# Two of 128 gathered columns fetched row by row from SyncE, and three gather groups carried over a turn's end

### What does this kernel compute?

```python
x = x + gnn0(layernorm(x), adj)              # graph attention, 4 edge kinds
x = x + ffn0(layernorm(x))                   # product-key memory, below
x = x + gnn1(layernorm(x), adj)              # 8-head masked attention and MLP
x = x + ffn1(layernorm(x))                   # slices and a two-way state-space mixer

def ffn0(x):                                 # HEADS = 8, TOPK = 16
    q = (x @ Wq).reshape(b, n, HEADS, DIM) * DIM ** (-0.5)
    kv_scores, indices = _pk(x, Wq_pk, pk_keys)   # 16 best of 16,384 keys, for each token and head
    ind = indices + offsets[None, None, :, None]
    k = einsum('bnhk,bnhkd->bnhd', kv_scores, keys_table[ind])
    v = einsum('bnhk,bnhkd->bnhd', kv_scores, values_table[ind])
    ...                                      # causal attention of q, k, v, times Wo
```

### Which lines change?

The last two of the 128 columns are no longer gathered by GpSimd. At a turn's start TensorE transposes their 2 x 128 indices out of `chosen`, VectorE multiplies them by 1,024 into byte offsets, and SyncE loads them into registers, 32 at a time, and issues one DMA of 1 KB for each row, 256 in a turn, into a buffer of its own, `rows`. SyncE waits for all carried groups to be summed before it writes `rows`, and for all rows to have landed before the turn ends. TensorE takes the last two matmuls of the last group from `rows`. Three groups are carried over the turn's end instead of two, so GpSimd issues ten gathers for the carried groups where it issued eight.

```diff
--- before.py
+++ after.py
@@ -27,6 +27,7 @@
 F32 = mybir.dt.float32
 I32 = mybir.dt.int32
 U32 = mybir.dt.uint32
+U8 = mybir.dt.uint8
 ALU = mybir.AluOpType
 ACT = mybir.ActivationFunctionType
 AX = mybir.AxisListType
@@ -65,13 +66,16 @@
 G_LAG = 3
 SLOTS = 2 * HEADS * GROUPS
 EARLY = 6
-CARRIED = 2
+CARRIED = 3
 IN_TURN = HEADS * GROUPS - CARRIED
 DIAGS, DIAG_AHEAD = 4, 6
 JUNK = 4
 FOLD_KEYS, FOLD = 6, 14
 FINAL, FINAL_SLOTS = 36, 5
 VECTOR_HEADS = ()
+BY_ROW = 2
+LOAD = 32
+ROW_BYTES = 4 * ROW
 
 
 PARAMS = [
@@ -115,6 +119,7 @@
 SIGNALS = """
 cols_in keys_in load_done const_done fold_row fold_mm fold_keys fold_out
 vector_steps scalar_steps
+row_ps row_idx row_in
 early_idx hand_idx hand_w hand_h2T hand_kv
 a_x_in a_adj_in a_var a_rstd a_h a_hT_ps a_hTa a_scores a_alpha a_p a_pT_ps a_pT a_o a_h2
 a_h2T_ps a_h2T a_sim_ps a_sims a_wdiff a_wexp
@@ -185,6 +190,8 @@
     m.idx_a = sb("idx_a", [128, HEADS * TOPK], U32)
     m.idx_g = sb("idx_g", [128, HEADS * TOPK], U32)
     m.idx_l = sb("idx_l", [128, CARRIED * GROUP], U32)
+    m.row_idx = sb("row_idx", [BY_ROW, 128], U32)
+    m.rows = sb("rows", [128, BY_ROW, ROW])
     m.w_a = sb("w_a", [128, HEADS * TOPK])
     m.w_g = sb("w_g", [128, HEADS * TOPK])
     m.kv_g = sb("kv_g", [128, HEADS, ROW])
@@ -349,8 +356,10 @@
     def gathered_by(graph, n):
 
 
-        per_turn = HEADS * GROUPS // RING
-        return (graph * per_turn + n // RING + 1) * (16 * GROUP)
+        short = BY_ROW if n % RING == RING - 1 else 0
+        per_turn = HEADS * TOPK // RING - short
+        so_far = (n // RING + 1) * GROUP - (short if n == HEADS * GROUPS - 1 else 0)
+        return (graph * per_turn + so_far) * 16
 
 
     c_at = {(9 * k) // 4: k for k in range(26)}
@@ -368,16 +377,38 @@
                 sp.dma_start(m.factors[:, KEY_COLS:], dram["factors"][:, KEY_COLS:]).then_inc(s["load_done"], 16)
             if do_c:
                 sp.dma_start(m.cadj[:, :], dram["adj"][c]).then_inc(s["c_adj_in"], 16)
+
+            def fetch_rows(column, part):
+
+                tokens = slice(part * LOAD, (part + 1) * LOAD)
+                _, found = nc.values_load_multi_w_load_instructions(
+                    m.row_idx[column:column + 1, tokens], engines=[mybir.EngineType.SP],
+                    min_val=0, max_val=(HEADS * NK_HEAD - 1) * ROW_BYTES, skip_runtime_bounds_check_because="two key numbers and a head number")
+                for j, at in enumerate(found):
+                    token = part * LOAD + j
+                    sp.dma_start(m.rows[token:token + 1, column, :].bitcast(U8),
+                                 dram["table_bytes"][:, bass.ds(at, ROW_BYTES)])\
+                        .then_inc(s["row_in"], 16)
+
+            if do_g:
+                sp.wait_ge(s["row_idx"], 1)
+                if do_c:
+                    sp.wait_ge(s["g_carried"], CARRIED)
+                for column in range(BY_ROW):
+                    for part in range(128 // LOAD):
+                        fetch_rows(column, part)
             if do_d:
                 sp.wait_ge(s["d_out"], 1)
                 sp.dma_start(dram["out"][d], m.dout[:, :]).then_inc(s["d_stored"], 16)
                 sp.wait_ge(s["d_stored"], 16)
+            if do_g:
+                sp.wait_ge(s["row_in"], 16 * 128 * BY_ROW)
 
         @block.gpsimd
         def _(pool):
             def gather(n, columns):
 
-                for k in range(GROUP):
+                for k in range(GROUP - (BY_ROW if n == HEADS * GROUPS - 1 else 0)):
                     pool.indirect_dma_start(
                         out=m.ring[:, n % RING, k, :], out_offset=None, in_=dram["table"],
                         in_offset=bass.IndirectOffsetOnAxis(ap=columns[:, k:k + 1], axis=0),
@@ -444,8 +475,10 @@
             def sum_group(h, r, n):
 
                 for k in range(GROUP):
+                    at = k - (GROUP - BY_ROW)
+                    by_row = n == HEADS * GROUPS - 1 and at >= 0
                     last = pe.matmul(m.G0[:, 0:ROW], m.diag[:, groups_before(h, r) % DIAGS, k, :],
-                                     m.ring[:, n % RING, k, :],
+                                     m.rows[:, at, :] if by_row else m.ring[:, n % RING, k, :],
                                      start=(r == 0 and k == 0), stop=(r == GROUPS - 1 and k == GROUP - 1))
                 return last
 
@@ -656,6 +689,9 @@
                                          start=(q == 0), stop=(q == KC - 1))
                     last.then_inc(s["d_f_ps"], 1)
 
+            if do_g:
+                transpose(m.A0[0:BY_ROW, 0:128], m.chosen[:, HEADS - 1, TOPK - BY_ROW:], 128)\
+                    .then_inc(s["row_ps"], 1)
             if do_c:
 
                 for n in range(IN_TURN, HEADS * GROUPS):
@@ -1278,6 +1314,9 @@
                 dve.wait_ge(s["hand_h2T"], 1)
             if do_g:
                 step(dve.tensor_copy(m.hand_g[:, :, :], m.hand_a[:, :, :]))
+            if do_g:
+                dve.wait_ge(s["row_ps"], 1)
+                dve.tensor_scalar(m.row_idx[:, :], m.A0[0:BY_ROW, 0:128], float(ROW_BYTES), None, ALU.mult).then_inc(s["row_idx"], 1)
             for slot in range(SLOTS):
                 if do_a:
                     stage_a(slot)
@@ -1296,7 +1335,8 @@
 
 
 def two_layers(nc, x, adj, table, params, factors, out, graphs=B):
-    dram = {"x": x, "adj": adj, "table": table, "params": params, "factors": factors, "out": out}
+    dram = {"x": x, "adj": adj, "table": table, "params": params, "factors": factors, "out": out,
+            "table_bytes": table.rearrange("r c -> (r c)").unsqueeze(0).bitcast(U8)}
     with ExitStack() as ctx:
         m = lay_out_memory(nc, ctx)
         s = {name: ctx.enter_context(nc.semaphore(name)) for name in SIGNALS}
```

### Where does the old version spend its time?

The page is one execution under the profiler, slowest core; times in us unless marked ns, Lnnn a source line. Parts: engine busy times, 40 slices in busy tenths (PEclk is TensorE's granted clock), DMA queues, the critical chain, the costliest instruction groups (busy, mean ns, idle before and its releaser), DMA issues. The chain is left out here.

```text
span 10574.2 us, 147419 instructions
## 1 busy us (share of the span) xinstructions
PE 8004.0 (76%) x39744; PEld 6199.8 (59%) x39744; DVE 5639.8 (53%) x35342; ACT 5376.5 (51%) x16589; POOL 7843.6 (74%) x8211
## 2 busy tenths in 40 slices
PE   5777777777777777777777777777777777777777
PEld 3555655566556556555565565565655655655555
DVE  5545545555555455555554554555555645545542
ACT  3455555555555555555555455555555554555553
POOL 5777777777777777777777777777777777777773
PEclk7888888888888888888888888888888887888887
DMA  3333333333333333333333333333333333333331
GB/s 110 106 106 106 105 106 106 105 106 105 105 106 105 106 106 105 106 106 105 106 105 106 105 105 106 106 105 106 105 105 106 105 106 106 105 106 106 105 106 47
DMA packets 431000, 1102.58 MB, mean 104 GB/s; under 512 B 135360, under 2 KB 168128, under 8 KB 430336
## 3 DMA queue, kind: packets, MB, share of 16 engines
q0 software_dynamic: 393216, 1074.27, 35.3%
q1 hardware_dynamic: 37312, 24.28, 0.8%
HBM read 1093.81 MB, written 4.19 MB: 104 GB/s over the span
## 5 line engine op out<-in xcount | busy, mean ns | idle before, releaser
L381 POOL DMA_INDIRECT ring<-table,idx_g x7656 | 7330.1, 957 | 2359.4 <-issue 2295.1
L447 PE MATMUL G<-ring,diag 128*128 128x256 f32 x16384 | 4921.9, 454 | 1570.2 <-DMA ring<-table,idx_g 1109.5
L447 PEld LDWEIGHTS G<-ring,diag 128*128 128x128 f32 x16384 | 3552.3, 226 | 2635.2 <-DMA ring<-table,idx_g 1360.5
L759 ACT ACTIVATE diag<-ident,w_g 128x128 f32<-128x128 f32 x8192 | 2586.2, 390 | 1032.8 <-PE G L447 1028.2
L1056 DVE SCALAR_TENSOR_TENSOR junk<-iota,posf,ci 128x54 f32<-128x54 f32 x7680 | 1557.4, 269 | 11.2
L1056 DVE DVE_READ_ACCUMULATOR junk<-iota,posf,ci 128x1 f32 x7680 | 607.6, 79 | 0.0
L1272 DVE COPY idx_g<-idx_a 128x128 uint32<-128x128 uint32 x64 | 15.8, 246 | 1105.9 <-issue 1059.2
L381 POOL DMA_INDIRECT ring<-table,idx_l x512 | 485.3, 948 | 156.1 <-issue 138.8
L973 DVE FIND_INDEX8 topi<-top,sims 128x8 uint32<-128x128 f32 x2048 | 554.6, 281 | 0.0
L970 DVE MAX8 top<-sims 128x8 f32<-128x128 f32 x2048 | 483.8, 276 | 8.6 <-ACT sims L705 6.2
L775 ACT ACTIVATE catt<-catt,cnm 128x128 f32<-128x128 f32 x1024 | 394.8, 387 | 180.6 <-DVE cnm L1139 178.6
(11 more groups left out here) (250 smaller groups left out, 11638.0 us busy)
## 6 DMA issues: line engine op xcount, KB each, us to landing
ring<-table,idx_g POOLq DMA_INDIRECT x7656
ring<-table,idx_l POOLq DMA_INDIRECT x512
params_sb<-params SPq DMA_DIRECT2D x1, 6010.0 KB, 17.7
ax<-x SPq DMA_DIRECT2D x64, 64.0 KB, 2.7
aadj<-adj SPq DMA_DIRECT2D x64, 64.0 KB, 2.6
cadj<-adj SPq DMA_DIRECT2D x64, 64.0 KB
out<-dres SPq DMA_DIRECT2D x64, 64.0 KB
ring<-factors SPq DMA_DIRECT2D x1, 1024.0 KB, 8.0
```

The costliest lines, as they stand in the source:

```text
L381: pool.indirect_dma_start(out=m.ring[:, n % RING, k, :], out_offset=None, in_=dram["table"], in_offset=bass.IndirectOffsetOnAxis(ap=column ...
L447: last = pe.matmul(m.G0[:, 0:ROW], m.diag[:, groups_before(h, r) % DIAGS, k, :], m.ring[:, n % RING, k, :], start=(r == 0 and k == 0), sto ...
L759: last = act.activation(m.diag[:, before % DIAGS, k, :], m.ident[:, :], ACT.Copy, scale=m.w_g[:, at:at + 1])
```

### How long did it take before?

| | |
|---|---|
| time, median of 3 | 10550.07 us (10545.92 to 10552.24) |
| profiled execution: time, span | 10576.1 us, 10574.2 us |
| GpSimd (POOL) busy | 7843.6 us (74%) |
| TensorE (PE) matmul busy | 8004.0 us (76%) |
| VectorE (DVE) busy | 5639.8 us (53%) |
| ScalarE (ACT) busy | 5376.5 us (51%) |
| DMA engines' mean share, software queue | 35.3% |
| granted TensorE clock, mean | 0.847 |

### What happened to the run time?

Change in run time: -1.7%.

| | before | after |
|---|---|---|
| time, median of 4 | 10549.02 us (10545.92 to 10552.24) | 10372.17 us (10362.03 to 10376.27) |
| ratio after / before | | 0.9831 (95% interval 0.9814 to 0.9848) |
| profiled execution's span | 10574.2 us | 10360.3 us |
| GpSimd gathers | 8192 | 8064 |
| mean granted TensorE clock | 0.847 | 0.861 |

The change is faster by 177 us. The median lies 3 us outside the forecast range, whose low end was 10375 us; 161 us had been forecast. The profiled execution of before took 10576.1 us, 27 us more than the median of its four runs, and that of after 10 us less than its median, so the spans differ by 214 us; the medians are what counts.

The account below looks back on a forecast made before the run. The prediction took GpSimd's gathers as the bound: 128 fewer at 1.26 us save 161 us, with the added work on SyncE, TensorE and VectorE fitting, so 10550 - 161 = 10389 us; predicted 10390 us, range 10375 to 10950.

Parts of the forecast that it names:

- What bounds the kernel: GpSimd's in-loop gathers set the pace: 128 gathers of 1.26 us make a turn of about 161 us.
- The gathers taken away: On GpSimd, 2 of 128 gathers fewer in each of 64 turns: 64 x 2 x 1.26 = 161 us gained.
- The turn's end: Eight carried gathers cover the barrier; new indices arrive at 5242.25, before the first new gather at 5243.64; no gain counted.
- the third carried group: Ten gathers carried over the turn's end last 12.6 us; no gain for this entered the sum.
- these 38 us: GpSimd's total in-loop wait for indices, 38 us in the profile before; named but not in the sum.
- SyncE fits: SyncE's 256 row transfers per turn, about 0.5 us a row, 128 us, fit some 148 us; GpSimd keeps the pace.
- a window of 148 us: SyncE's time for rows in a turn of 158.5 us, 0.575 us a row after landing is paid.
- The start: SyncE may begin rows when the third carried group is summed, about 16 us after the first carried gather began.
- TensorE's transpose and VectorE's multiplication: Instructions added on TensorE and VectorE lie in those engines' idle time; no cost in the sum.
- The other side of the forecast: SyncE becomes the bound: 256 rows take 166 us, a turn about 177 us, about 11,550 us; slower given 0.34.

### Why was the prediction right in its direction and too small in its size?

**What bounds the kernel: right.** GpSimd issues its gathers one after another at 1.25 us, and the time falls with their number. With three groups carried in both, 126 gathers in a turn instead of 128 took the mean turn from 161.01 to 158.58 us: 2.43 us for two gathers.

**The gathers taken away: right.** The forecast was 161 us for 128 gathers. The kernel before with three groups carried took 0.9977 of its time, the whole change 0.9831; the difference is 154 us, with some 20 us of room either way. Without any row transfer, 126 gathers in a turn instead of 128 were worth 157 us (10363.52 us against 10520.45, three groups carried in both).

**The turn's end: wrong, and this is the step that put the time outside the range.** The forecast said that the eight gathers carried over a turn's end cover the barrier, because in the one turn it read the indices came 1.4 us before they were needed. It priced the third carried group at nothing. But that turn was one with TensorE's granted clock at full speed in the last sum. In 44 of 63 turn ends the clock stood at or near 0.50 there; the sum took 3.78 us in their median instead of 1.99, the indices were ready 1.8 us later, and in 39 of 63 GpSimd waited more than 0.1 us beyond its usual 0.30. The waits of the kernel before had the sign of it: 38.1 us for the index copy in 42 waits, of which 42 x 0.30 = 12.6 us is the usual gap between gathers and 25.5 us real loss. The forecast named these 38 us and left them out of its sum. Carrying three groups with all 128 columns still on GpSimd took 10520.45 us against 10543.39 for the kernel before, taken beside it: 23 us. With that term the forecast would have been about 10549 - 161 - 25 = 10363 us, 9 us below the measured 10372.17. That the time fell just outside the range rather than just inside is chance: two of the four runs, at 10375.51 and 10376.27 us, lie inside. The low end stood only 15 us under the forecast, less than the term left out. The high end, 10950 us, did not hold the 11,550 us that the forecast itself gave for SyncE as the bound.

**The third group is also what lets the two columns pay.** The forecast counted that two columns fewer shorten the carried stretch, but never priced a change with two groups carried. With the rows fetched by SyncE and two groups carried, six gathers cover 7.5 us where the indices take 8.3 to 10.7 at most turn ends; the kernel took 10489.17 us, only 54 us faster than before, and GpSimd idled 135.8 us beyond its usual gaps in the profiled execution.

**SyncE fits: right, with an estimate 30% too high.** The forecast took 0.5 us a row, 128 us, against a window of 148 us. A row took 0.386 us, 98.9 us for 256: its issue is 0.225 us and rows stand 0.32 us apart, where the 64 KB loads that the estimate was read from took 0.33 to 0.39 and stood 0.43 and 0.58 apart. The register load adds 0.07, the figure that the forecast used without a row to show it. The start was put too early: the forecast had SyncE begin about 16 us after the first carried gather, and the first row went out 19.7 us after it in the median, behind the third group's sum and a register load of 2.1 us. Nothing hung on either size, as SyncE still has time left: the change without any row transfer took 10363.52 us, 0.9826 of the time before against 0.9831 with it. TensorE's transpose and VectorE's multiplication, put at nothing, showed no cost either: no turn end had a gap above 0.31 us. The other side of the forecast, SyncE as the bound, is real but lies one column further: with three columns, 384 rows of 0.389 us and some 14 us around them made a turn of 163.8 us in the median, and the kernel took 10720.68 us, 1.8% slower than before. By the same 14 us SyncE had 158.6 - 14 = about 145 us in a turn of the change, an estimate near the 148 us of the forecast.

**The cause of the outcome.** The kernel is 177 us faster because its bounding engine, GpSimd, has 128 gathers fewer (154 us) and no longer stops at turn ends (23 us); what took over the work cost nothing that these runs can tell from zero. The 154 us are what is left of the 177 after the 23, so that the two add up is no proof; 157 us from the pair of kernels without row transfers is the separate measure. The split also depends on the order: with two groups carried the two columns gave 54 us, and the third group then 122.

### What carries over to other kernels?

Where one queue's issue time sets the pace, as here, the time falls by about the price of what is moved off it, up to the point where the engine that takes the work becomes the bound; that point is found from the taker's whole cycle, its waits and barriers included, not only from the price of the work. Where work carried over a barrier hides the barrier, compare the cover with the slowest of the barrier's arrivals over many turns, since a single turn may be a favourable one, and recount the cover when the carried work itself shrinks. A wait row with a small total is read less the usual gap in it, and then priced: here 25 of 10574 us was a seventh of the gain of 177.

### What did the runs show of the hardware that was not expected?

A single-row load of 1 KB from SyncE, with its address from a register, is issued in 0.225 us and another can follow 0.32 us after it starts; a 128-partition load of 64 KB took 0.33 us at least. In the queue table of the profile's page the packets of the hardware queue rose from 37312 to 70080 and the bytes from 24.28 to 41.12 MB:

```profile
q1 hardware_dynamic: 70080, 41.12, 1.4%
```

The Trainium skill, page "DMA: Bandwidth & Descriptors", section "Why a DMA increments its semaphore by 16 and not by 1", says that of a DMA issued in hardware each engine that takes part posts a write to the semaphore, and that the sequencer adds the rest of the 16 at once. The trace agrees as far as it goes: there is one small packet for one data packet, and by that rule a row goes through one DMA engine.

The same page of the Trainium skill, section "Latency and other measured facts", gives a `tensor_load` a floor of about 600 ns. No run here loads a single value; the loads of 32 values in one go took 2.13 us in the median, 0.07 us a value.

TensorE's granted clock reached GpSimd, which in the loop only issues gathers: with the last sum of a turn at or near 0.50 the new indices came 1.8 us later in the kernel before (10.29 us after the first carried gather instead of 8.51), and where six gathers were carried GpSimd's gap beyond its usual 0.30 us was 3.14 us on average instead of 1.20. With ten carried, no turn end had a gap above 0.31 us, at either level.
